# A first row tile sent ahead through the opening of a gated cross-attention block, with marks and key-loop steps moved

**Profiler page.** How to read it: one execution, slowest core, us unless ns; L and a number is a source line. 1 busy time by engine, 2 the same in 40 slices (tenths; PEclk the granted TensorE clock), 3 DMA queues, 4 the chain that set the end, 5 groups by cost and what they waited for, 6 DMA issues and landing times.

```text
span 292.4 us, 5424 instructions
## 1 busy us (share of the span) xinstructions
PE 278.4 (95%) x2012; PEld 268.8 (92%) x2012; DVE 208.7 (71%) x704; ACT 164.0 (56%) x312; POOL 80.4 (28%) x72
## 2 busy tenths in 40 slices
PE   6989999959999999989999999999999999999995
PEld 6988989949999999979999999989999999998984
DVE  3877799994876589797576589797576486545753
ACT  1727985710293987560194987560194986522652
POOL 1150930997201076000101077000101068001010
PEclk9999999998999999999999999999999999999999
DMA  6999324000240154200150153300060130000011
GB/s 195 355 302 380 126 57 170 2 1 0 75 151 2 36 180 137 90 2 0 47 180 3 36 179 100 127 2 1 20 207 0 38 108 2 0 3 0 1 38 36
DMA packets 22738, 24.81 MB, mean 85 GB/s; under 512 B 4020, under 2 KB 18872, under 8 KB 22712
## 3 DMA queue, kind: packets, MB, share of 16 engines
q1 hardware_dynamic: 21624, 24.20, 25.2%
q10 hardware_dynamic: 1088, 0.27, 0.4%
HBM read 22.37 MB, written 2.10 MB: 84 GB/s over the span
## 4 chain that ended last, share of the span: by engine, by line
PE 65%; ACT 14%; DVE 14%; issue 3%; DMA 2%; SPq 0%; DVEq 0%
PE s_ps L504 19%; PE acc L692 19%; PE e_ps L504 12%; PE e_ps L499 8%; PE acc L725 5%; ACT e_ps L871 4%; DVE cT_lo L1027 3%; ACT pt_hi L876 3%; ACT probs L822 2%; DMA wT<-in_L_xattn_Wk_dram 2%; DVE pt_lo L1210 1%; DVE junk L1127 1%; ACT pt_hi L808 1%; ACT wabs L845 1%; DVE pt_lo L996 1%
## 5 line engine op out<-in xcount | busy, mean ns | idle before, releaser
L692 PE MATMUL acc<-pt_hi,c_hi 128*128 128x256 f32 (+1 forms) x208 | 61.3, 295 | 0.0
L692 PE MATMUL acc<-pt_hi,c_lo 128*128 128x256 f32 (+1 forms) x208 | 59.0, 284 | 0.0
L692 PE MATMUL acc<-pt_lo,c_hi 128*128 128x256 f32 (+1 forms) x208 | 59.0, 284 | 0.0
L504 PE MATMUL s_ps<-cT_hi,qT_hi 128*128 128x400 f32 (+1 forms) x128 | 48.1, 376 | 4.5 <-DVE qT_lo L991 3.4
L996 DVE TENSOR_TENSOR pt_lo<-e_ps,pt_hi 128x512 fp32r<-128x512 f32 (+1 forms) x64 | 37.0, 587 | 15.3 <-ACT pt_hi L808 14.4
L438 POOL TENSOR_TENSOR c_lo<-c_raw,c_hi 128x1024 fp32r<-128x1024 f32 (+1 forms) x16 | 31.2, 1990 | 53.5 <-ACT c_hi L830 43.4
L481 POOL TENSOR_TENSOR xr<-xr,tb 128x256 f32<-128x256 f32 x16 | 12.1, 775 | 121.0 <-DVE xn L1118 121.0
L808 ACT ACTIVATE pt_hi<-e_ps 128x512 fp32r<-128x512 f32 (+1 forms) x64 | 31.5, 510 | 23.6 <-PE e_ps L499 23.6
L1064 DVE CUSTOM_DVE_ANT_0 probs<-s_ps,mbias 128x402 f32<-128x402 f32 (+1 forms) x64 | 36.5, 570 | 11.6 <-issue 11.4
L504 PE MATMUL s_ps<-cT_hi,qT_lo 128*128 128x400 f32 (+1 forms) x128 | 44.6, 348 | 0.0
L504 PE MATMUL s_ps<-cT_lo,qT_hi 128*128 128x400 f32 (+1 forms) x128 | 44.6, 348 | 0.0
(11 more groups left out here) (124 smaller groups left out, 590.8 us busy)
## 6 DMA issues: line engine op xcount, KB each, us to landing
cT_raw<-in_ctx_turned_dram SPq DMA_DIRECT2D x12, 512.0 KB, 5.8
c_raw<-in_ctx_dram SPq DMA_DIRECT2D x4, 1536.0 KB
xr<-in_x_dram SPq DMA_DIRECT2D x4, 512.0 KB, 4.2
out_dram<-xr SPq DMA_DIRECT2D x7, 256.0 KB, 2.1
mask_i<-in_mask_SxS_ik_dram SPq DMA_DIRECT2D x4, 400.2 KB, 8.1
xl<-in_x_dram SPq DMA_DIRECT2D x3, 512.0 KB, 4.0
w1raw<-in_L_ffn_W_dram SPq DMA_DIRECT2D x1, 1024.0 KB, 9.2
w2raw<-in_L_ffn_W_dram SPq DMA_DIRECT2D x1, 1024.0 KB, 11.3
```

What stands on the lines that cost most here:

```text
L504: ins = nc.tensor.matmul(ps, l, r, start=start and i == 0, stop=stop and i == len(parts) - 1)
L692: ins = nc.tensor.matmul(acc[h][:, d * D:(d + 1) * D], l, r, start=k == 0 and d == 0 and i == 0, stop=k == KT - 1 and d == DC - 1 and i == ...
```

**Timings so far.**

| what | before |
|---|---|
| median of 3 runs | 294.08 us |
| the profiled execution | 294.25 us |
| its span in the profile | 292.4 us |
| PE busy | 278.4 us (95%) |
| DVE busy | 208.7 us (71%) |
| ACT busy | 164.0 us (56%) |
| POOL busy | 80.4 us (28%) |
| mean granted TensorE clock | 0.994 of full |

**Task.**

```python
def _ternary(w):
    scale = jnp.maximum(jnp.mean(jnp.abs(w)), 1e-08)
    return jnp.clip(jnp.round(w / scale), -1.0, 1.0)

q = _layernorm(x) @ Wq + bq; k = ctx @ Wk + bk; v = ctx @ Wv + bv
scores = jnp.where(mask == 0, -1e9, einsum('bqd,bkd->bqk', q, k) / 4)
attn = einsum('bqk,bkd->bqd', softmax(scores), v)
x = x + tanh(g_xattn) * (attn @ Wo + bo)
h = gelu(einsum('bsd,fd->bsf', _layernorm(x), _ternary(W1)) + b1)
return x + tanh(g_ffn) * (einsum('bsf,df->bsd', h, _ternary(W2)) + b2)
```

**Patch.** In the opening, row tile 0 is loaded, normalized, transposed (V0) and multiplied (G0) by itself, and its scores begin; rows 1 to 3 follow (V1, V2, G1, G2, one product of 384 columns for each half of the queries). Loads and key splits are reordered: POOL splits key columns 0 and 2, DVE 1 and 3. In the second attention loop, Q1 moves from key tile 2 to 1, K1 from the first loop into the second (2), K2 and K3 from 1 and 2 to 6 and 7, O0 to 4, the scores N0 and N1 one tile later, and the gain of the rows behind the first attention subtraction. The mark "weight below the lower threshold" is now made by ACT in two passes (Relu, Sign), for W1 (a0 to a3) and W2 (b0 to b3); DVE keeps one pass of rounding for W1, POOL two instead of three for W2. A3 moves into the tail. The plan is shared by all batches, but the marks and the opening belong to batch 0.

```diff
-PRO = ["M", "X0", "X1", "UB", "UC", "G0", "G1", "Wvo", "bvo"]
-
-PRO_SCORES = {"G1": [0, 1, 2, 3, 4], "Wvo": [5], "bvo": [6, 7]}
+PRO = ["M", "V0", "UB", "G0", "UC", "Wvo", "V1", "V2", "bvo", "G1", "G2"]
+
+PRO_SCORES = {"UC": [0, 1], "Wvo": [2], "V2": [3], "G2": [4, 5, 6, 7]}
 WARM = 11
 SCORE = {n: [f"T{n - AHEAD}"] for n in range(AHEAD, NS)}
 KEY = [{0: ["T8"], 1: ["T11", "T10"], 2: ["T9"], 3: ["T12"], 5: ["T13", "T15"], 8: ["T14"],
-        9: ["X0", "X1", "K0"], 11: ["K1"], 12: ["Q0"]},
-       {1: ["K2"], 2: ["Q1", "K3", "O0"], 4: ["N0"], 5: ["N1"], 9: ["N2"]}]
+        9: ["X0", "X1", "K0"], 12: ["Q0"]},
+       {1: ["Q1"], 2: ["K1"], 4: ["O0"], 5: ["N0"], 6: ["N1", "K2"], 7: ["K3"], 9: ["N2"]}]
 TAIL = ["N3", "Y0", "O1", "H0", "N4", "H1", "H2", "N5", "H3", "F0", "N6", "F1", "Y1", "F2", "N7",
         "H4", "F3", "H5", "H6", "H7", "F4", "F5", "F6", "F7"]
@@ -90,8 +90,10 @@
 LAST_KEY = {2: ["O0"], 9: ["Y0"]}
 GELU_AT = 5
-FIRST_KEY = [{1: ["S1", "S2"], 4: ["A0"], 6: ["A1"]},
-             {3: ["A2"], 5: ["O0"], 7: ["A3"]}]
+FIRST_TAIL = ["N3", "Y0", "O1", "H0", "N4", "A3", "H1", "H2", "N5", "H3", "F0", "N6", "F1", "Y1",
+              "F2", "N7", "H4", "F3", "H5", "H6", "H7", "F4", "F5", "F6", "F7"]
+FIRST_KEY = [{1: ["S1", "S2"], 3: ["a0"], 4: ["A0"], 7: ["a1"], 10: ["a2"]},
+             {1: ["A1", "a3"], 2: ["b0"], 5: ["b1"], 8: ["A2", "b2"], 9: ["b3"]}]
@@ -103,8 +105,7 @@
 LN_AT = (10, 11, 12, 13, 14, 15, 16, 18, 20, 26)
-LN2_KEY = (4, 4, 4)
-FIRST_LN2_KEY = (6, 6, 6)
+LN2_KEY = (5, 5, 6)
 LN2_TAIL = ("O1", "O1", "H1")
 LAST_LN2_TAIL = ("O1", "H1", "H2")
...
-            load_first_x(sp, 1)
             load_weight(wT[:, 0, :, :], WqT, qk_loaded)
             load_weight(wT[:, 1, :, :], WkT, qk_loaded)
             load_columns(0, 0)
+            load_columns(0, 1)
             load_mask(0)
-            for g in range(1, 4):
-                load_columns(0, g)
-            load_mask(1)
+            load_columns(0, 2)
+            load_columns(0, 3)
+            load_weight(wT[:, 2, :, :], WvT, vo_loaded)
+            load_weight(wo[:], Wo, vo_loaded)
             for i, g in enumerate((g_x, g_f)):
                 sp.dma_start(graw[:, i:i + 1], g.partition_broadcast(P)).then_inc(bias_loaded, 16)
-            load_weight(wT[:, 2, :, :], WvT, vo_loaded)
-            load_weight(wo[:], Wo, vo_loaded)
             for dst, src in ((tb1, bo), (tb2, b2)):
                 sp.dma_start(dst[:], src.partition_broadcast(P)).then_inc(bias_loaded, 16)
             load_column(sp, b1c, b1, bias_loaded)
+            load_mask(1)
             load_mask(2)
             load_context(0)
...
-                    for g in (1, 2):
+                    for g in (0, 2):
...
-                        tiles, mark = slice(2 * i, 2 * i + 2), far_below[:, i % 2, :]
-                        mark = mark.rearrange("p (a n) -> p a n", a=2)
-                        if i >= 1:
-                            pool.wait_ge(far_ready, i)
-                        w = w2raw[:, tiles, :]
-                        nc.gpsimd.tensor_scalar(mark, w, thr[:, 1, 1:2], None, ALU.is_lt
-                                                ).then_inc(far_mark, 1)
-                        nc.gpsimd.tensor_scalar(far_above[:].rearrange("p (a n) -> p a n", a=2), w,
+                        tiles = slice(2 * i, 2 * i + 2)
+                        pool.wait_ge(mark_step, marks_done(f"b{i}") - 1)
+                        nc.gpsimd.tensor_scalar(w2raw[:, tiles, :], w2raw[:, tiles, :],
                                                 thr[:, 1, 0:1], None, ALU.is_gt
-                                                ).then_inc(far_mark, 1)
-                        pool.wait_ge(far_mark, 2 * i + 2)
-                        nc.gpsimd.tensor_tensor(w2T[:, tiles, :],
-                                                far_above[:].rearrange("p (a n) -> p a n", a=2),
-                                                mark, ALU.subtract).then_inc(far_ready, 1)
+                                                ).then_inc(far_above, 1)
+                        pool.wait_ge(far_above, i + 1)
+                        pool.wait_ge(mark_step, marks_done(f"b{i}"))
+                        nc.gpsimd.tensor_tensor(w2T[:, tiles, :], w2raw[:, tiles, :],
+                                                pair(far_below[:]), ALU.subtract
...
-                    pe.wait_ge(e_free, PRO.index("X1") + 1)
-                    q = slice(2 * i * P, 2 * (i + 1) * P)
-                    for j in range(DC):
+                    pe.wait_ge(e_free, PRO.index("V2" if i else "V0") + 1)
+                    q = slice(P, TOK) if i else slice(0, P)
+                    n = q.stop - q.start
+                    for j in (i - 1,) if i else range(DC):
                         m = slice(j * P, (j + 1) * P)
                         parts = []
                         for d in range(DC):
                             parts += [(m_hi[:, d, m], xT_hi[:, d, q]),
                                       (m_hi[:, d, m], xT_lo[:, d, q]),
                                       (m_lo[:, d, m], xT_hi[:, d, q])]
-                        ins = split_product(ps[:, j * D:(j + 1) * D], parts, True, True)
+                        at = 0 if i else j * P
+                        ins = split_product(ps[:, at:at + n], parts, True, True)
                 elif kind == "Q":
                     pe.wait_ge(e_free, Batch(b - 1).use("X1") + 1)
...
                                      accum_out=wsum[:, i:i + 1]).then_inc(wsum_ready, 1)
+
+            def mark_tile(name):
+
+                i, w = int(name[1:]), "ab".index(name[0])
+                src = (w1raw[:, :, D * i:D * (i + 1)], w2raw[:, 2 * i:2 * (i + 1), :])[w]
+                done = marks_done(name)
+                if i == 0:
+                    act.wait_ge(e_free, Batch(0).use(f"S{w + 1}") + 1)
+                if done > 2:
+                    act.wait_ge(mark_step, done - 2)
+                nc.scalar.activation(pair(under[:]), src, ACT.Relu, bias=thr[:, w, 1:2],
+                                     scale=-1.0).then_inc(mark_step, 1)
+                act.wait_ge(mark_step, done - 1)
+                if w == 0 and i >= 2:
+                    act.wait_ge(tern_ready, i - 1)
+                if w == 1 and i >= 1:
+                    act.wait_ge(far_ready, i)
+                nc.scalar.activation(far_below[:] if w else below[:, i % 2, :], under[:],
+                                     ACT.Sign).then_inc(mark_step, 1)
...
-                if name == "M":
+                if name == "V0":
+                    columns_high(0, 0)
                     act.wait_ge(qk_bias_loaded, 32)
                     act.wait_ge(const_ready, 5)
                     replicate(0, bkc)
-                if name == "X1":
-                    columns_high(0, 0)
-                    columns_high(0, 1)
-                    columns_high(0, 2)
                 if name == "G0":
-                    columns_high(0, 3)
-                if name == "G1":
+                    for g in range(1, 4):
+                        columns_high(0, g)
                     act.wait_ge(bv_loaded, 16)
                     replicate(1, bvc)
-                if name == "Wvo":
-                    act.wait_ge(bias_loaded, 5 * 16)
...
@@ -1032,17 +1059,14 @@
                 i = int(name[1:])
                 src, dst = (a[:, :, D * i:D * (i + 1)] for a in (w1raw, w1T))
                 mark = below[:, i % 2, :].rearrange("p (a n) -> p a n", a=2)
-                if i == 0:
-
-                    dve.wait_ge(e_free, Batch(0).use("S1") + 1)
-                if i >= 2:
-                    dve.wait_ge(tern_ready, i - 1)
-                link(nc.vector.tensor_scalar(mark, src, thr[:, 0, 1:2], None, ALU.is_lt))
+                dve.wait_ge(mark_step, marks_done(f"a{i}"))
                 nc.vector.scalar_tensor_tensor(out=dst, in0=src, scalar=thr[:, 0, 0:1], in1=mark,
                                                op0=ALU.is_gt, op1=ALU.subtract
                                                ).then_inc(tern_ready, 1)
...
                         dve.wait_ge(mask_ready, n // NCH + 1)
-                    if n == 3:
-                        dve.wait_ge(e_free, PRO.index("UC") + 1)
-                        row_terms(0)
                     mask_scores(0, n)
-                    if n in (1, 4, 6):
-                        mask_to_bias((1, 4, 6).index(n) + 1)
+
+            def exchanged(*names):
+                for name in names:
+                    i = PRO.index(name)
+                    if by_act(name):
+                        low(i, pro_hi(name), name, i % EB, 0)
+                    else:
+                        take(i, name, i % EB)
+
+            dve.wait_ge(x_loaded[0], 16)
+            ln_stats(xl, 0, 1)
+            ln_seed(0, 1)
+            ln_round(0, 0, 1)
+            ln_round(1, 0, 1)
+            ln_apply(xl, xl, xt_ready, 0, 1)
+            dve.wait_ge(x_loaded[1], 16)
+            ln_stats(xl, 1, TT)
```

(29 more changed lines are left out.)

**Effect.** New time over old: 1.0115, so slower.

The changed kernel is slower: it took 297.5 to 297.7 us against 294.1 before, a ratio of 1.0115 with a 95% interval of 1.0063 to 1.0167. Two of its four executions ran in a slower state, at 302 us, and are in no comparison here. The profiled execution took 297.51 us, with a span of 295.7 us.

What follows compares the result with a forecast made beforehand. The prediction took PE to set the pace over most of the span, with one long stall in batch 0. From 294.1 us it took 5.0 and 0.5 off and added 0.8, giving 289.4 us, range 287.0 to 292.0.

Steps and rivals of the forecast that it cites:

- the opening: Start of batch 0: issue gap of 0.61 us saved and first exponentials earlier, estimated at -0.5 us.
- the stall in the second key loop: Batch 0, PE's 3.4 us wait for Q1's low part and the slow score piece behind it: all gone, -5.0 us.
- the allowance for short waits: New short waits in the opening and from ACT's marks in the first loop: 0.8 us added.
- Postponing itself: Opening: Wvo and the products for rows 1 to 3 move behind the first scores, PE's work postponed rather than removed.
- The first exponential: Opening, on ACT: the first exponentials were to start earlier than 23.66 us, within the -0.5 us.
- One wait that it named: First key loop: ACT's marks delay its exponentials, counted within the 0.8 us added.
- Later batches "stay as they are": Batches after batch 0: no such wait there, so no change in time.
- The strongest way to slower: Opening gaps slow the matmuls behind them, ACT's marks hold up first-loop transposes: 6 to 7 us lost, 296 us; slower 0.06.

**Why the prediction was wrong.**

The prediction was 289.4 us, with a chance of 0.86 on faster. The kernel took 297.5, which is 8.1 us more. Three terms of the sum were mis-sized: the opening, the stall in the second key loop, and the allowance for short waits. (In what follows M is the folded weight matrix, G1 and G2 are the query products of rows 1 to 3 in the opening, Q1 is one of the next batch, N0 to N2 are that batch's first score pieces, K1 and K2 are splits of its keys, of which ACT makes the high and DVE the low part, and a0 to a3 and b0 to b3 are the marks on ACT.)

**Main cause of the loss: the opening.** The prediction gave it -0.5 us, since the first scores start earlier and the work behind them is only postponed; all new short waits were to fit into 0.8 us. With the old opening put back alone, the kernel took 294.73 us, 1.0011 of before; with the new opening alone the kernel before took 298.55. The first scores came 2.94 us sooner, and yet the first transposes of probabilities came 2.73 us later. These windows run from the start of the span to those transposes, first before, then after (length; then busy us of PE, PEld, DVE, ACT, POOL):

```profile
0.00:28.63 28.63, 25.24 (x140) 23.45 (x141) 19.23 (x74) 13.61 (x25) 6.07 (x12) 1.00 0.95 306
```
```profile
0.00:31.36 31.36, 25.93 (x138) 23.55 (x139) 22.22 (x87) 14.89 (x28) 6.31 (x12) 1.00 0.95 301
```

So of the 2.73 us, 2.04 are new idle time of PE (3.39 to 5.43 us) and 0.69 are more work. Postponing itself came out nearly even, as forecast: PE had 2.64 us less to do ahead of the first scores and 3.34 more behind them. (Wvo, which the prediction counted among what moves, stood behind the first scores before as well, at 22.21 us.) The step failed in the waits that the new order makes, and in a term that it left out. That term is the new cut of the query products: 24 of 256 columns became 12 of 128 and 12 of 384. In these traces they start every 0.12, 0.11 and 0.18 us, so the smaller ones save next to nothing; by these rows the new cut costs some 0.6 us, an estimate.

The waits of PE behind the first scores are 0.62 us for the low part of key columns, 0.76 for the layernorm of rows 1 to 3, and 1.42 ahead of the fifth score piece, while G2's result went through ACT and DVE; before, the idle time there was 0.47 us in all. The last one was fully exposed:

```profile
25.50 0.58 ACT L819 ACTIVATE qT_hi<-e_ps,uc 128x384 fp32r<-128x384 f32 x1 [0.47 <-PE e_ps L507]
25.98 1.14 ACT L833 ACTIVATE probs<-probs,nmax 128x1024 f32<-128x1024 f32 x1
26.11 0.62 DVE L1018 SCALAR_TENSOR_TENSOR qT_lo<-e_ps,uc,qT_hi 128x384 fp32r<-128x384 f32 x1 [0.27 <-ACT qT_hi L819]
...
26.88 0.42 PE L507 MATMUL s_ps<-cT_hi,qT_hi 128*128 128x402 f32 x1 [1.42 <-DVE qT_lo L1018]
```

The high part at 25.50 us, the low part at 26.11, the score at 26.88: the next item on PE's list is that score. The same lines refute another half of the step. The first exponential was to start earlier than 23.66 us and started at 25.98, though its maximum was there at 24.5: ACT had G1 and G2 ahead of it on its list.

Behind the wait for the layernorm stands, at least in part, the new split of the keys between DVE and POOL:

```profile
14.46 3.00 POOL L457 TENSOR_TENSOR cT_lo<-cT_raw,cT_hi 128x1024 fp32r<-128x1024 f32 x1 [1.78 <-ACT cT_hi L848]
```
```profile
15.65 1.84 DVE L1122 TENSOR_SCALAR scaled<-mv 128x3 f32<-128x3 f32 x1
```

The first small step of that layernorm took 1.84 us and ended with POOL's split, at 17.5; the same step took 0.17 us where POOL was idle (in the run with this layernorm moved ahead). In the two other profiled runs with this order it took 1.17 and 1.34 us, and again ended when POOL's split did. How much each of the three waits is worth was not separated: the two trials that moved one thing in the opening (this layernorm earlier on DVE, 304.47 us; the loads of the biases earlier, 304.55 us) held up M's low part.

**The stall of 3.4 us: right place, wrong yield.** The prediction took 5.0 us for the wait on Q1 and the slow piece behind it, reasoning that 3.0 us of DVE work leaves its way. The wait on Q1 did go. But the work did not vanish: K2 now stands between layernorm and the piece N2 that needs it, and ACT, which splits K1 and K2 first, had the marks ahead of them. These waits of ACT and DVE between 58 and 80 us show it (for far_below the marks of W2, held by POOL):

```profile
ACT far_below L876 <- POOL w2T L478: 4.8, 3, 2.4
...
DVE cT_lo L1054 <- ACT cT_hi L848: 1.7, 1, 1.7
ACT below L876 <- DVE w1T L1063: 1.0, 1, 1.0
```

The mark a3 waited 1.0 us for DVE to free its buffer, K1's high part came behind it, and DVE stood still 1.7 us for K1. With a3, b0 and b1 moved behind the key splits, K2's turn on DVE came 0.9 us sooner, counted from the first transposes of probabilities. In the changed kernel it came at 72.57:

```profile
72.57 2.04 DVE L1054 TENSOR_TENSOR cT_lo<-cT_raw,cT_hi 128x1024 fp32r<-128x1024 f32 x1
```
```profile
72.38 1.15 POOL L478 TENSOR_TENSOR w2T<-w2raw,far_below 128x512 fp32r<-128x512 f32 x1
```
```profile
74.72 0.67 PE L507 MATMUL s_ps<-cT_hi,qT_hi 128*128 128x400 f32 x1 [2.48 <-issue]
```

PE waited 2.48 us, and the piece took 2.34 us where 1.09 is usual: 3.7 of the 5.0 us were still there under another name. With the three marks moved, the time fell by 1.2 us with the new opening (297.6 to 296.38) and by 1.8 us with the old one (294.73 to 292.93). What remained was a wait of 1.3 us, and it came from DVE's side, since K2's high part was then ready 3.4 us ahead of DVE. Most of that is DVE's own order. The rest is POOL: K2's split took 2.04 us in the changed kernel and 1.78 with the marks moved, both times beside a pass of POOL over W2, where K1's took 1.23 and 1.22. Those passes wait for ACT's marks and now start at 67.52 us; before they started at 51.07. No run moved them alone.

**The allowance of 0.8 us for short waits was too small.** It was to cover all of the opening's gaps, of which the one behind G2 alone took 1.4 us, and the marks on ACT. One wait that it named and one that it did not cost 0.9 us each besides. In the first key loop ACT made the mark a0 ahead of an exponential on which PE's transposes waited:

```profile
49.77 0.71 ACT L869 ACTIVATE under<-w1raw,thr 128x512 f32<-128x512 f32 x1
50.52 0.63 ACT L876 ACTIVATE below<-under 128x512 bf16<-128x512 f32 x1
51.06 0.76 ACT L833 ACTIVATE probs<-probs,nmax 128x577 f32<-128x577 f32 x1
```

A mark takes ACT 0.71 + 0.63 = 1.34 us; it had taken DVE about 0.48. In the tail, PE waited 0.9 us for the last rounding of W1, which DVE now does there. These two waits, 1.8 us together, outweigh the 1.3 us that the stall gave back. That fits the 294.73 us of the plan and the marks with the old opening: nothing won.

By these rows the 8.1 us divide into 3.2 for the opening (2.7 lost where 0.5 gained was forecast), 3.7 for the stall, and 1.0 for the two waits beyond the allowance, with 0.4 given back by later batches; the rest was not traced.

**Later batches "stay as they are"** held to 0.2 us each: batch 1 took 66.2 us after and 66.4 before (169.67 - 103.48 and 166.18 - 99.78 between the same products in the two chains).

**The strongest way to slower** had named short gaps in the opening, the clock and the marks on ACT, with 296 us, and gave a slower kernel 0.06. It came closest to what happened. It took the gaps to be short and dear by the clock alone; in the profiled execution the clock in the opening stayed at 1.00, and the gaps themselves made the loss.

**What to carry to other kernels.**

Before work is postponed to start a first tile sooner, follow the first tile and the rest through every engine of the new order and add up the waits; here moving 3.34 us of products was nearly free, but PE's idle time up to the transposes rose from 3.39 to 5.43 us, and a start 2.94 us earlier became transposes 2.73 us later. Price the smaller products by their own rows, too. When a stall is removed by moving one engine's work behind it, follow that work to the consumer that it still has, and check each in-order engine on the way: 1.34 us for a mark on an ACT with idle time to spare still made K1, and through it K2 and the scores, late. Where a long wait is left over in a trace, ask which item of which list was reached last, and whether an instruction ahead of the wait took longer than its kind does elsewhere.

**What the hardware showed that was not expected.**

PE's clock made some waits expensive. In the run with the layernorm of rows 1 to 3 moved ahead of M's low part, PE stood idle for 2.6 and 2.0 us ahead of the first query product; the granted clock was then 0.62 of full between 16 and 30 us, and products of 128 columns started every 0.21 us instead of 0.11: the step from the 2.4 GHz level to 1.2. In windows of that run it is 0.50 from 14 to 26 us and 1.00 from 27 us on, with PE at work but for a wait of 1.5 us. The Trainium skill ("TensorE: Matmul & The Clock Gate", "What's actually happening") says that the throttled state is the default and that activity releases it; the trace agrees that the level fell after idle time and came back with PE at work. The link from wait to clock was not one to one: ahead of N2 a wait of 2.5 us brought the clock down in the changed kernel (the piece behind took 2.34 us), and with the old opening a wait of 2.5 us did not (its window shows 1.00, the piece took 1.33).

DVE and POOL hold each other up on operations as plain as a subtraction and a scaling. In the same run three applications of the layernorm, 128x256 each, took 3.09 us beside one key split on POOL, where the changed kernel needs 1.06:

```profile
9.95 3.09 DVE L1145 TENSOR_SCALAR xl<-xl,mv,rs 128x256 f32<-128x256 f32 x3
10.13 2.44 POOL L457 TENSOR_TENSOR cT_lo<-cT_raw,cT_hi 128x1024 fp32r<-128x1024 f32 x1 [8.64 <-ACT cT_hi L848]
```

The excess of 2.0 us is close to the length of POOL's instruction. The other way round, POOL's split at 14.46 us in the changed kernel took 3.00 us, beside one of DVE's that ended at 15.23, where the one before it took 2.37. The Trainium skill ("SBUF — State Buffer", "Who interferes with whom") says that the two share a pair of ports, and that, where both need it, the instruction that is first holds it to its end while the other stands still; these rows agree.
